# Turning the normalized rows by DMA in fp16 halves instead of by TensorE transposes in fp32, from chunk 12 on

### Which function is being tuned?

```python
xn = layernorm(x)                              # x: (8, 1024, 256), no affine part
v  = xn @ Wkv[256:].T + bkv[256:]
# over the 1024 steps, one state W (256 x 256) for the whole batch of 8:
def step(W, inp):
    xt, vt = inp
    y = xt @ W.T
    err = y - vt
    gW = scale * (err.T @ xt)                  # scale = 2 / (8 * 256)
    return (W - eta * gW, y)
_, s = scan(step, W0, (xn, v))
# mixture of 16 experts, top 6 of the softmax of xn @ router_w.T + router_b, weights normalized:
ffn = sum_e (xn @ expert_w[e]) * gate[:, e]
out = x + s * silu(ffn)
```

### Which lines change?

From chunk 12 on (`FLIPPED_FROM = 7 + 5`) the two transposes of TensorE and the two copies of ScalarE are gone. ScalarE writes the normalized rows of chunk k+5 once more as fp16 (`high_rows`), GpSimd subtracts for the low half of chunk k+4 in row layout (`low_rows`), and one DMA of the sync queue turns both halves, 128x512 fp16, into the buffer that holds `xt_hi` and `xt_lo` (`flip`). The fp32 form `xt` is the sum of the two turned fp16 halves: VectorE adds one 128x128 half and GpSimd the other, two iterations ahead of their use (`full`). The Gram products wait for the DMA, the products with the state for the adds. One piece of the experts' products moves ahead of the first `memory_half` of each iteration. The stores of the results are issued from the same loop as the transposing DMAs.

```diff
--- before.py
+++ after.py
@@ -74,6 +74,11 @@
 PIECES, AHEAD = 12, 2
 
 
+FLIPPED_FROM = FIRST_ITER + NORM
+ROWS_RING, LANDINGS = 4, 3
+FULL = 2
+
+
 def program(nc, x_in, small_in, expert_in, out):
     ctx = ExitStack()
     with ctx:
@@ -122,8 +127,9 @@
         rstd = root[3]
         xs = sb("xs", [P, X_RING, D])
         xt = sb("xt", [P, X_RING, HALVES, P])
-        xt_hi = sb("xt_hi", [P, T_RING, HALVES, P], FP16)
-        xt_lo = sb("xt_lo", [P, T_RING, HALVES, P], FP16)
+        xt16 = sb("xt16", [P, T_RING, 2, HALVES, P], FP16)
+        xt_hi, xt_lo = xt16[:, :, 0], xt16[:, :, 1]
+        xs16 = sb("xs16", [P, ROWS_RING, 2, D], FP16)
 
         m1 = sb("m1", [P, 2, 2, P])
         m2 = sb("m2", [P, 2, 2 * P])
@@ -232,6 +238,11 @@
         turned = sem("turned")
         xt_ready = sem("xt_ready")
         lo_ready = sem("lo_ready")
+        rows_high = sem("rows_high")
+        rows_low = sem("rows_low")
+        landed = [sem(f"landed{n}") for n in range(LANDINGS)]
+        first_full = sem("first_full")
+        second_full = sem("second_full")
         gram_done = sem("gram_done")
         top_ready = sem("top_ready")
         m1_ready = sem("m1_ready")
@@ -315,6 +326,14 @@
         def chunk(j):
             return 0 <= j < CHUNKS
 
+        def flipped(j):
+            return FLIPPED_FROM <= j < CHUNKS
+
+        def landing(j):
+
+            n = j - FLIPPED_FROM
+            return landed[n % LANDINGS], 16 * (n // LANDINGS + 1)
+
 
         G52, G56, G60, G62 = range(GROUPS - 4, GROUPS)
 
@@ -332,12 +351,32 @@
                     sp.dma_start(small[:], small_in).then_inc(small_loaded, 16)
                 if n == 2:
                     sp.dma_start(w_raw[:], expert_in).then_inc(w_loaded, 16)
-            for g in range(GROUPS):
+
+            def flip(j):
+
+                sp.wait_ge(rows_low, j - FLIPPED_FROM + 1)
+                sp.wait_ge(experts_done, j - T_RING + 1)
+                if flipped(j - LANDINGS):
+                    sp.wait_ge(*landing(j - LANDINGS))
+                sp.dma_start_transpose(xt16[:, j % T_RING].rearrange("p v h t -> p (v h) t"),
+                                       xs16[:, j % ROWS_RING].rearrange("p v d -> p (v d)")).then_inc(landing(j)[0], 16)
+
+            def store(g):
                 if g < G60:
                     sp.wait_ge(out_ready, g + 1)
                 else:
                     sp.wait_ge(last_out, g - G60 + 1)
                 sp.dma_start(out[:, of(g), :], result[:, of(g), :]).then_inc(stored, 16)
+
+            for k in range(FIRST_ITER, CHUNKS - TURN):
+                if flipped(k + TURN):
+                    flip(k + TURN)
+                for g in range(GROUPS):
+                    if OUT_ITER[g] == k - 1:
+                        store(g)
+            for g in range(GROUPS):
+                if OUT_ITER[g] >= CHUNKS - TURN - 1:
+                    store(g)
             sp.wait_ge(stored, 16 * GROUPS)
 
         @block.gpsimd
@@ -408,6 +447,21 @@
                 r, t = j % X_RING, j % T_RING
                 nc.gpsimd.tensor_tensor(xt_lo[:, t].rearrange("p h t -> p (h t)"), xt[:, r].rearrange("p h t -> p (h t)"),
                                         xt_hi[:, t].rearrange("p h t -> p (h t)"), ALU.subtract).then_inc(lo_ready, 1)
+
+            def low_rows(j):
+
+                pool.wait_ge(rows_high, j - FLIPPED_FROM + 1)
+                if flipped(j - ROWS_RING):
+                    pool.wait_ge(*landing(j - ROWS_RING))
+                r, s = j % X_RING, j % ROWS_RING
+                nc.gpsimd.tensor_tensor(xs16[:, s, 1, :], xs[:, r, :], xs16[:, s, 0, :], ALU.subtract).then_inc(rows_low, 1)
+
+            def full(j):
+
+                pool.wait_ge(*landing(j))
+                pool.wait_ge(mem_done, j - X_RING + 1)
+                nc.gpsimd.tensor_tensor(xt[:, j % X_RING, 1], xt_hi[:, j % T_RING, 1], xt_lo[:, j % T_RING, 1],
+                                        ALU.add).then_inc(second_full, 1)
 
             def first_factor(j):
 
@@ -532,10 +586,14 @@
                     unscaled_gates(g)
                 if chunk(k - GATE_LAG):
                     pairs(k - GATE_LAG)
-                if chunk(k + TURN):
+                if flipped(k + TURN):
+                    low_rows(k + TURN)
+                elif chunk(k + TURN):
                     low_part(k + TURN)
                 if chunk(k - GATE_LAG):
                     quarters(k - GATE_LAG)
+                if flipped(k + FULL):
+                    full(k + FULL)
                 for g in range(GROUPS):
                     if SILU_ITER[g] == k:
                         before_silu(g)
@@ -585,6 +643,12 @@
                     act.wait_ge(grad_done, j - X_RING + 1)
                 nc.scalar.activation(xs[:, j % X_RING, :], x_all[:, j, :], ACT.Identity, bias=shift[:, j:j + 1],
                                      scale=rstd[:, j:j + 1]).then_inc(xn_ready, 1)
+
+            def high_rows(j):
+                act.wait_ge(xn_ready, j + 1)
+                if flipped(j - ROWS_RING):
+                    act.wait_ge(*landing(j - ROWS_RING))
+                nc.scalar.activation(xs16[:, j % ROWS_RING, 0, :], xs[:, j % X_RING, :], ACT.Copy).then_inc(rows_high, 1)
 
             def turned_high(j):
                 act.wait_ge(turned, j + 1)
@@ -763,14 +827,14 @@
             turned_squares_out(8)
             fourths_out(8)
             for k in range(FIRST_ITER, LAST_ITER):
-                if chunk(k + TURN):
+                if chunk(k + TURN) and not flipped(k + TURN):
                     turned_high(k + TURN)
                 if chunk(k + PROD4):
                     product4_out(k + PROD4)
                 error_out(k)
                 if chunk(k + SQUARE):
                     squares_out(k + SQUARE)
-                if chunk(k + TURN):
+                if chunk(k + TURN) and not flipped(k + TURN):
                     turned_full(k + TURN)
                 if chunk(k + PROD4):
                     eighths_out(k + PROD4)
@@ -778,6 +842,8 @@
                     normalize(k + NORM)
                 if chunk(k + SQUARE):
                     turned_squares_out(k + SQUARE)
+                if flipped(k + NORM):
+                    high_rows(k + NORM)
                 for g in group_after(k, MARKED):
                     exponent(g)
                 if chunk(k + SQUARE):
@@ -922,6 +988,13 @@
                     dve.wait_ge(first_ready, j - 1)
                 nc.vector.tensor_tensor(m1[:, j % 2], gram_ps.unsqueeze(1).broadcast_to([P, 2, P]), masks[:],
                                         ALU.mult).then_inc(m1_ready, 1)
+
+            def full(j):
+
+                dve.wait_ge(*landing(j))
+                dve.wait_ge(mem_done, j - X_RING + 1)
+                nc.vector.tensor_tensor(xt[:, j % X_RING, 0], xt_hi[:, j % T_RING, 0], xt_lo[:, j % T_RING, 0],
+                                        ALU.add).then_inc(first_full, 1)
 
             def top_logits(j):
                 dve.wait_ge(resid_ready, j + 1)
@@ -1289,6 +1362,8 @@
                 top_logits(k)
                 for j in fresh:
                     statistics(j)
+                if flipped(k + FULL) and not fresh:
+                    full(k + FULL)
                 update(k)
                 for j in fresh:
                     mean_and_variance(j)
@@ -1301,6 +1376,8 @@
                     sum_experts(k - GATE_LAG - 1)
                 for g in routed:
                     weights_total(g)
+                if flipped(k + FULL) and fresh:
+                    full(k + FULL)
 
 
             sum_experts(CHUNKS - 8)
@@ -1379,8 +1456,11 @@
                 nc.tensor.matmul(norm_ps, ones[:], largest[:], start=True, stop=True).then_inc(norm_done, 1)
 
             def gram(j):
-                pe.wait_ge(xt_ready, 2 * (j + 1))
-                pe.wait_ge(lo_ready, j + 1)
+                if flipped(j):
+                    pe.wait_ge(*landing(j))
+                else:
+                    pe.wait_ge(xt_ready, 2 * (j + 1))
+                    pe.wait_ge(lo_ready, j + 1)
                 if j >= 1:
                     pe.wait_ge(m1_ready, j)
                 hi, lo = xt_hi[:, j % T_RING], xt_lo[:, j % T_RING]
@@ -1445,6 +1525,10 @@
                     pe.wait_ge(state_ready, j + 1)
                 if j == 0 and h == 0:
                     pe.wait_ge(vr_ready, 1)
+                if flipped(j) and h == 0:
+                    pe.wait_ge(first_full, j - FLIPPED_FROM + 1)
+                elif flipped(j):
+                    pe.wait_ge(second_full, j - FLIPPED_FROM + 1)
                 ins = nc.tensor.matmul(mem_ps, xt[:, j % X_RING, h, :], state_vr[:, h, :], start=(h == 0),
                                        stop=(h == HALVES - 1))
                 if h == HALVES - 1:
@@ -1693,13 +1777,13 @@
                     piece = AHEAD + n
                     experts(k - EXPERT_LAG + piece // PIECES, piece % PIECES)
 
+                beside(0)
                 memory_half(k, 0)
-                beside(0)
```

(6 more changed lines are left out.)

### Where does the old version spend its time?

The page is one execution under the profiler, slowest core; times in us unless marked ns, Lnnn a source line. Parts: engine busy times, 40 slices in busy tenths (PEclk is TensorE's granted clock), DMA queues, the critical chain, the costliest instruction groups (busy, mean ns, idle before and its releaser), DMA issues. The chain is left out here.

```text
span 266.6 us, 9500 instructions; the slowest of 8 cores (266.3 to 266.6 us)
## 1 busy us (share of the span) xinstructions
PE 259.0 (97%) x2829; PEld 252.8 (95%) x2829; DVE 225.1 (84%) x1093; ACT 158.3 (59%) x655; POOL 190.6 (72%) x481
## 2 busy tenths in 40 slices
PE   7999999999999999999999999999999999999993
PEld 7879899999999999999999999999999999999782
DVE  3999867988989798998999798998898696868876
ACT  1479484666566655666566655665566655654293
POOL 4138857796779867796779877796779867575773
PEclk9999999999999999999999999999999999999997
DMA  6999600000000000000000000000000000000000
GB/s 154 288 339 339 243 0 2 2 2 2 12 1 15 2 0 14 2 12 4 12 0 14 5 0 12 2 12 2 11 5 12 0 4 12 2 12 1 12 14 20
DMA packets 4226, 10.68 MB, mean 40 GB/s; under 512 B 720, under 2 KB 2768, under 8 KB 3280
## 3 DMA queue, kind: packets, MB, share of 16 engines
q1 hardware_dynamic: 4176, 10.07, 12.3%
HBM read 9.02 MB, written 1.05 MB: 38 GB/s over the span
## 5 line engine op out<-in xcount | busy, mean ns | idle before, releaser
L430 POOL TENSOR_TENSOR pair<-prod 128x256 f32<-128x256 f32 x62 | 45.0, 727 | 28.5 <-DVE prod L971 26.7
L1483 PE MATMUL e_bank<-w_hi,xt_hi 128*128 128x256 f16 x240 | 64.1, 273 | 0.0
L1483 PE MATMUL e_bank<-w_hi,xt_lo 128*128 128x256 f16 x240 | 63.0, 273 | 0.0
L1483 PE MATMUL e_bank<-w_lo,xt_hi 128*128 128x256 f16 x240 | 61.8, 273 | 0.0
L409 POOL TENSOR_TENSOR xt_lo<-xt,xt_hi 128x256 f16<-128x256 f32 x63 | 42.2, 670 | 12.1 <-ACT xt L599 10.3
L593 ACT ACTIVATE xt_hi<-t_bank 128x256 f16<-128x256 f32 x63 | 24.1, 382 | 40.5 <-PE t_bank L1361 40.4
L586 ACT ACTIVATE xs<-x_all,shift,root 128x256 f32<-128x256 f32 x64 | 37.7, 594 | 6.9 <-DVE shift L860 6.9
L1448 PE MATMUL chain_bank<-state_vr,xt 128*128 128x80 f32 x256 | 41.5, 260 | 0.0
L971 DVE TENSOR_TENSOR prod<-e_bank,gate 128x512 f32<-128x512 f32 x59 | 40.2, 682 | 0.9 <-PE e_bank L1483 0.4
L1448 PEld LDWEIGHTS chain_bank<-state_vr,xt 128*128 128x128 f32 x256 | 37.7, 191 | 0.1
L1462 PE MATMUL chain_bank<-err,xs 128*128 128x32 f32 x252 | 35.5, 239 | 0.0
(11 more groups left out here) (171 smaller groups left out, 805.6 us busy)
## 6 DMA issues: line engine op xcount, KB each, us to landing
x_all<-x_rows SPq DMA_DIRECT2D x7, 1024.0 KB, 18.9
out_rows<-z_sum SPq DMA_DIRECT2D x15, 64.0 KB, 1.7
x_all<-x_rows SPq DMA_DIRECT2D x2, 256.0 KB, 3.7
x_all<-x_rows SPq DMA_DIRECT2D x1, 512.0 KB, 6.8
w_raw<-experts SPq DMA_DIRECT2D x1, 512.0 KB, 8.6
bias_state<-small SPq DMA_DIRECT2D x1, 104.5 KB, 4.4
out_rows<-z_sum SPq DMA_DIRECT2D x2, 32.0 KB, 1.5
```

What stands on the lines that cost most here:

```text
L430: nc.gpsimd.tensor_tensor(pair[:, j % 3].rearrange("p e c -> p (e c)"), prod[:, j % 3, 0:half].rearrange("p e c -> p (e c)"), prod[:, j % ...
L1483: ins = nc.tensor.matmul(bank[:, own, :], x, w[:, own, :], start=(piece == 0), stop=(piece == PIECES - 1), skip_group_check=True)
```

### How long did it take before?

| | before |
|---|---|
| time, median of 3 | 269.06 us (268.7 to 271.5) |
| profiled execution: span of the slowest core | 266.6 us (cores 266.3 to 266.6) |
| PE busy | 259.0 us (97%) |
| DVE busy | 225.1 us (84%) |
| POOL busy | 190.6 us (72%) |
| ACT busy | 158.3 us (59%) |
| DMA bytes | 10.68 MB, most of them in the first 12% of the span |

### Did it help?

Slower: a run takes 12.3% more time than it did.

The new kernel takes 302.45 us (301.84 to 303.1), the kernel before 269.25 us in the same comparison: a ratio of 1.123, 95% interval 1.118 to 1.129, 33 us slower. Times are medians over all executions of a kernel and ratios go by the undisturbed ones alone: in some executions, of the kernel before too, the cores of one die show a lower clock and the time is up to 15% longer, and leaving these out moves a median by less than 0.4 us.

A forecast was written before the change was run, and what follows sets the result against it. TensorE's issue order was taken to pace the kernel at 3.75 us a chunk; Gram products waiting for the transfer would add 0.2 us over about 50 chunks, some 9 us, giving 277 us, range 258 to 301.

The forecast's parts named there:

- Step 1: TensorE's issue order, 45 to 245 us: it paces the kernel at about 3.75 us per chunk, VectorE close behind.
- Step 2: Two fp32 transposes leave TensorE: 0.21 us a chunk, 11 us over 52 chunks; VectorE limits the return to 6 to 10.
- the strongest way to the other side: Transposing transfer lands within 2.6 us, hides behind existing slack, removed TensorE work shows: 261 us; chance of faster 0.32.
- Step 3: Transposing DMA of 128 KB in short turned pieces: about 3.4 us, between 1.7 (64 KB store) and 3.7 (256 KB load).
- Step 4: Gram loop waiting for its transfer: 3.8 plus 3.4 plus 0.45 us, 7.65 for two chunks, 3.83 each, routed near 3.95.
- The last step to 277 us: Whole kernel: 0.2 us a chunk above 3.75, for about 50 chunks some 9 us more, giving 277 us.
- the case without waits: Free transfer: VectorE, with an add of 0.2 to 0.25 us, at 3.5 to 3.6 us a chunk; 259 to 263 us.
- 4.5 us of transfer: Transposing DMA taking 4.5 us or more: the kernel would take 300 us or beyond.

### Why the direction was right and the size, the range and one mechanism were wrong

I forecast 277 us, 258 to 301, slower. It took 302.45 us, 33 us more than before instead of 8.

**Main cause.** The Gram products of TensorE (of a chunk's turned fp16 rows with themselves) wait for the transposing DMA, which starts too late: the row subtraction that it needs stands in GpSimd's list behind the pair sum, and that waits for VectorE's gating. Moving GpSimd's row subtraction from behind the pair sum to the head of its iteration, with every instruction and transfer kept, brought 302.45 to 281.01 us and TensorE's wait (on the slowest core) from 21.9 to 2.6 us. Letting the Gram products read an older, already landed chunk, with nothing moved, gave the same, 280.38 us. The rest is told apart by leaving more out of the kernel with the early subtraction: without the two adds that rebuild the fp32 chunk 273.09 us, and with the experts' pieces also back in their old order 269.16 us, where the kernel before took 269.55 us in the same comparison. So of the 33 us about 21 are the wait and what it brings (the lower clock among it), 8 the adds, 4 the order of the pieces. The shares depend on the order in which things are removed: the adds taken out first brought 15 us, since they also delay the issue of the transfers.

**Step 1, TensorE paces the kernel at 3.75 us a chunk:** right for the kernel before.

**Step 2, the transposes hold TensorE 0.21 us a chunk, so 6 to 10 us would come back if the transfer were free (259 to 263 us, with VectorE as the next limit): wrong.** The 0.21 us were read rightly, but they were not the last limit. They lay between the product with the state and the error product, whose input VectorE makes from the former. Before, these two started 0.90 us apart. Without the transposes 0.69 would be left, but they stay 0.77 us apart, because the residual is not there sooner; and behind that halt the stretch up to the Gram products takes 1.47 instead of 1.40 us. Of 0.21 us, 0.05 are left (3.70 for 3.75 us) in the old order of pieces, and the change's own order, with only two pieces in that gap, has 3.80 us, more than before. With wait and adds gone the kernel took 269.16 us, no gain. So the strongest way to the other side, 261 us with a fast transfer, was not to be had either.

**Step 3, 128 KB take 3.4 us, an estimate between a 64 KB store of 1.7 and a 256 KB load of 3.7 us: mis-sized.** The median was 2.4 us from issue to landing. A straight line between these two rows gives 2.4 us for 128 KB; the 1 us that I put on it for short pieces stood in no row. The Trainium skill's page "DMA: Bandwidth & Descriptors", in "Anatomy of one DMA", fits a DMA issued from GpSimd as 2.0 us plus its bytes at 436 GB/s; an estimate from that for 128 KB is 2.3 us. The trace, of a transposing DMA of the sync queue, agrees within 0.1 us; no run here has a plain transfer of this size to set beside it.

**Step 4, the wait feeds itself, two chunks taking 3.8 us from the end of one Gram product to the end of the next low half, the transfer, and 0.45 us of Gram products: the mechanism was there, the sum was wrong.** Put 2.4 us of transfer in it and it gives 3.33 us a chunk, no wait at all, and still TensorE waited 21.9 us. The transfer, taken too long, and the rest of the loop, taken too short, offset each other in part. (The last step to 277 us was loose as well: 3.83 us is only 0.08 over 3.75, and the 0.2 us that I multiplied by 50 was the excess of the routed chunks alone.)

The 3.8 us were those of the quickest chunks. Over chunks 14 to 59 of the slowest core this stretch takes 3.8 to 5.2 us in the kernel before, 4.3 on average. So the slack that a transfer could hide behind was short already there: the low half that ends at 158.62 is needed at

```profile
160.69 0.22 PE L1388 MATMUL gram_bank<-xt_hi 128*128 128x128 f16 x1
```

2.07 us later, less than the 2.48 us from low half to Gram product by DMA. I had read these 2.1 us, and still let a transfer of up to 2.6 us hide behind the slack. The same stretch is 4.85 us on average in the changed kernel and 4.3 with the adds left out. With 4.85 and 2.48 the sum gives 3.92 us a chunk, an estimate from these rows; about 4.4 were measured, and late landings and the clock, below, are of the size of the rest. What the sum left out:

- The stretch held the gating, the pair sum and the subtraction at their durations of before. The adds lengthen it (VectorE's add 0.27 us, GpSimd's 0.42 us ahead of the tanh's input, the pair sum 0.94 instead of 0.73 us beside VectorE's add), and the routed chunks lengthen it most. The prediction had counted the adds as load only, in the case without waits. Where a Gram product of the changed kernel starts the least distance, 2.48 to 2.50 us, after its low half, the chunk takes 3.8 to 4.9 us. On the slower pair sum: the Trainium skill's "GPSIMD Engine Reference", "Key points", has GpSimd share its SBUF interfaces with VectorE and contend with VectorE instructions with two SBUF inputs. The adds are such instructions, and the trace agrees: the pair sum took 815 ns on average in the changed kernel and 731 ns with them left out.
- The loop waits for each landing, not for the median one. Over all 8 cores 91 of 416 landings came more than 2.6 us after the issue, the latest after 5.1. Eight waits of 0.9 to 2.7 us make up nearly 14 of the 16.4 us that the matmuls of the slowest core waited.
- After most of the long waits the granted clock fell for some microseconds to the lower of its levels (a 4 us window at 0.57, with 22 matmuls where the next window has 46; 0.8 us of it was still wait). Over the span of the slowest core the clock was 0.962; 3.8% of 301 us is 11 us of full-speed time, at most. The three cores with the clock at 0.994 to 0.998 were done after 287.8 to 291.0 us. No term of the forecast held this.

**The range.** With 4.5 us of transfer I had written 300 us or beyond. The time was reached with a transfer of 2.4 us, so the upper end was not a bound on the transfer but on everything that I had left out around it.

**Left open.** Why single landings are late was not isolated by a run. The packet records of the trace point to instruction fetches (see the last section).

### What carries over to other kernels?

When work leaves the busiest engine for a path with a round trip, ask first what dependent chain lay under the removed slot: 0.21 us taken from an engine that is always busy were worth 0.05 us, because the next result was not ready sooner. Then place the producer of the transfer in its engine's list so that the slack in the worst chunk, not the average one, exceeds the slowest landing: moving one instruction ahead of a waiting one was worth 21 us here. Take the stretch that feeds a loop from all its chunks, not from the quickest (4.3 us on average here, where 3.8 had been read). Cost small helpers (two adds of 0.27 and 0.42 us) by what stands behind them in their lists and beside them at the same memory, not by the busy share.

### What did the runs show of the hardware?

- One 128x512 fp16 transposing DMA is 512 packets of 256 bytes and 32 of 4 bytes. On the sync queue its issue takes 1.19 us (a 64 KB store's 0.57 us); in the median the first packet starts 1.13 us and the last of 256 bytes ends 1.96 us after the start of the issue, and the landing is seen at 2.4 us.
- Late landings coincide with instruction fetches (the queues of kind "instruction" on the page, 8 and 16 KB in one piece, 0.3 to 2 us each). Of the 416 transposes on all 8 cores of the changed kernel, 102 had such a fetch in flight between 1.13 and 2.1 us after their issue, when their packets move; 86 of these landed more than 2.6 us after the issue, against 5 of the other 314. With the subtraction first it was 106 of 114 against 4 of 302.

```profile
q8 instruction: 23, 0.38, 0.5%
q14 instruction: 28, 0.23, 0.3%
```

The latest landing of the slowest core shows how. The transpose issued at 133.66 us had all its packets of 256 bytes and 30 of the 32 small ones done by 135.73; from 135.66 to 137.62 a fetch of 16 KB was in flight, the last two small packets moved at 137.61, and of the 16 steps by which the landing is counted fifteen came by 136.05 and the last at 138.72. In another case, the transpose issued at 74.57 us, three packets of 256 bytes took 1.7 us each while a fetch of 16 KB from 75.89 on took 1.41 us. So fetches that hold 0.8% of the engines' time coincide with a late landing in one transpose of five: it has landed only when its slowest part has. The overlap is shown; that the fetch causes the delay is inferred from it.

- The granted clock of TensorE fell with some of its long waits and not with others: on the slowest core with four of five waits of 1.98 to 2.73 us, on core 3, whose mean clock was 0.998, with none of four waits of 2.0 to 2.8 us.
